# Combining the first two chunks of rows between the last shared units instead of behind them

**Trace summary.** How to read it: one execution, slowest core, us unless ns; L and a number is a source line. 1 busy time by engine, 2 the same in 40 slices (tenths; PEclk the granted TensorE clock), 3 DMA queues, 4 the chain that set the end, 5 groups by cost and what they waited for, 6 DMA issues and landing times.

```text
span 360.6 us, 7177 instructions
## 1 busy us (share of the span) xinstructions
PE 270.6 (75%) x1832; PEld 213.6 (59%) x1833; DVE 274.4 (76%) x702; ACT 188.1 (52%) x455; POOL 213.6 (59%) x268
## 2 busy tenths in 40 slices
PE   3544778999988879798876570998898989899300
PEld 2234557888877658586665450776676767677200
DVE  1569665696999899797859698598878778787691
ACT  1636673666736164453707370575556656665363
POOL 7084077658656777969666664015655565478581
PEclk9957899999999989989695686799999999999855
DMA  7996000101020202011030012011221112100713
GB/s 233 417 412 231 3 0 2 60 0 60 0 59 0 88 0 73 15 57 34 3 88 30 28 36 60 25 37 55 61 63 53 58 55 74 48 25 0 234 30 87
DMA packets 20935, 26.09 MB, mean 72 GB/s; under 512 B 2831, under 2 KB 16918, under 8 KB 20914
## 3 DMA queue, kind: packets, MB, share of 16 engines
q1 hardware_dynamic: 17568, 20.81, 17.4%
q0 software_dynamic: 2496, 4.27, 3.4%
q10 hardware_dynamic: 850, 0.76, 0.7%
HBM read 11.73 MB, written 15.01 MB: 74 GB/s over the span
## 4 chain that ended last, share of the span: by engine, by line
PE 36%; DVE 18%; POOL 16%; issue 14%; ACT 10%; DMA 3%; ACTq 1%; SPq 1%; DVEq 0%; POOLq 0%
POOL routed_rows L497 6%; PE ps L1367 5%; PE ps L1316 4%; PE ps L1366 4%; PE ps L1317 3%; PE ps L1318 3%; ACT dt L720 3%; PE ps L1210 3%; PE ps L1361 2%; POOL E L455 2%; PE ps L1227 2%; DMA hid<-in_hidden 2%; DVE cum L810 2%; PE ps L1330 2%; DVE hidT L1149 2%
## 5 line engine op out<-in xcount | busy, mean ns | idle before, releaser
L526 POOL DMA_INDIRECT routed_results<-cum,idc x46 | 48.9, 1063 | 17.8 <-issue 17.5
L1367 PE MATMUL ps<-w2p,U 128*128 (+1 forms) x248 | 48.8, 277 | 0.0
L1366 PE MATMUL ps<-w2p,V 128*128 (+1 forms) x248 | 45.9, 224 | 0.0
L1037 DVE TENSOR_TENSOR V<-dt,U 128x512 f16<-128x512 f32 x62 | 43.9, 708 | 2.1
L1035 DVE CAST U<-dt 128x512 f16<-128x512 f32 x62 | 27.3, 440 | 16.5 <-PE ps L1367 12.3
L497 POOL DMA_INDIRECT routed_rows<-rows,posu x32 | 32.1, 1002 | 11.7 <-issue 7.3
L720 ACT ACTIVATE dt<-ps,bcur 128x256 f32<-128x256 f32 x92 | 36.2, 483 | 0.6 <-PE ps L1318 0.6
L455 POOL TENSOR_TENSOR E<-E,DI 128x512 f32<-128x512 f32 x16 | 21.9, 1390 | 21.2 <-ACT E L630 21.2
L1210 PE MATMUL ps<-R,Bm 128*128 128x256 f32 x128 | 31.9, 406 | 1.3 <-ACT Bm L623 1.3
L1316 PE MATMUL ps<-xh,sc 128*128 128x256 f16 x92 | 25.6, 278 | 8.5 <-issue 6.0
L623 ACT COPY Bm<-R 32x512 f32<-32x512 f32 x32 | 19.7, 615 | 22.9 <-POOL R L432 22.3
(11 more groups left out here) (213 smaller groups left out, 792.4 us busy)
## 6 DMA issues: line engine op xcount, KB each, us to landing
routed_rows<-Pm SPq DMA_DIRECT2D x13, 660.0 KB, 14.2
cum<-routed_rows SPq DMA_DIRECT2D x23, 132.0 KB, 2.1
w1r<-in_w SPq DMA_DIRECT2D x9, 256.0 KB, 2.7
w2r<-in_w SPq DMA_DIRECT2D x9, 256.0 KB, 3.0
hid<-in_hidden SPq DMA_DIRECT2D x4, 256.0 KB, 5.1
cosT<-routed_results SPq DMA_DIRECT2D x2, 512.0 KB, 4.7
sinT<-routed_results SPq DMA_DIRECT2D x2, 512.0 KB, 6.7
out<-hidT SPq DMA_DIRECT2D x4, 256.0 KB, 2.3
```

The lines of the kernel that those rows point to most:

```text
L526: gp.indirect_dma_start(out=yk, out_offset=bass.IndirectOffsetOnAxis(ap=idc[:, par, s:s + 1], axis=0), in_=yr[:, par, s, :], in_offset=Non ...
L1037: v.tensor_tensor(gl[:, par, w], g[:, par, w], gh[:, par, w], ALU.subtract).then_inc(s_gl, 1)
L1366: te.matmul(Ob[par][:, s, 0, :], gl[:, par, c0:c0 + P], w2e[:, f, 0:P], start=False, stop=False)
L1367: m = te.matmul(both, gh[:, par, c0:c0 + P], w2e[:, f, :], start=False, stop=(f == FC - 1))
```

**Starting point.**

| | us |
|---|---|
| Time, median of 3 runs | 360.89 (360.88 to 361.15) |
| Profiled execution, span from first to last instruction | 360.6 |
| DVE busy | 274.4 (76%) |
| TensorE matmul busy | 270.6 (75%) |
| GpSimd busy | 213.6 (59%) |
| ACT busy | 188.1 (52%) |
| From 342.0 to 347.0: DVE, ACT, GpSimd, TensorE busy | 4.83, 1.34, 3.26, 0.00 |
| From 347.0 to 352.0: DVE, ACT, GpSimd, TensorE busy | 4.48, 4.29, 4.07, 0.00 |

**Reference program.**

```python
h_shared = _gelu(xf @ shared_w1 + shared_b1) @ shared_w2 + shared_b2
routing = jax.nn.softmax(xf @ router_w + router_b, axis=-1)
sel_w, sel_idx = jax.lax.top_k(routing, 2)
sel_w = sel_w / (jnp.sum(sel_w, axis=-1, keepdims=True) + 1e-09)
...                                    # combine: sel_w at the chosen experts
for e in range(8):
    h = _gelu(xf @ exp_w1[e] + exp_b1[e])
    y = h @ exp_w2[e] + exp_b2[e]
    residual = residual + combine[:, e:e + 1] * y
out = h_shared + residual
x = _layernorm(x + out)                # x is xf, the layer's input
```

**Patch.** In the lists of ACT, DVE and GpSimd the loop over units stops after unit 26, units 27 and 28 follow as before, and the parts of the combination are then placed before, between and behind units 29 and 30. `spread_rows` and `finish_rows` are the bodies of the former loops, given names. No instruction is added or dropped on any engine; TensorE's list and SyncE's are the same.

```diff
+TAIL = NU - 4
...
-            units(pool, unit)
+            units(pool, unit, TAIL)
...
-            weigh_second(0)
-            for c in range(NCH):
-                if c + 1 < NCH:
-                    weigh_second(c + 1)
+            def spread_rows(c):
                 w = slice(4 * c, 4 * c + 4)
                 pool.wait_ge(s_fmv, 4 * c + 4)
                 gp.tensor_tensor(frs[:, w], fmv[:, w, 1], epsl[:, :], ALU.add).then_inc(s_frs, 1)
                 pool.wait_ge(s_frs, 2 * c + 1)
                 gp.tensor_tensor(frs[:, w], frs[:, w], half[:, :], ALU.pow).then_inc(s_frs, 1)
+
+            for n in range(TAIL, NU - 2):
+                unit(n, n % 2)
+            weigh_second(0)
+            weigh_second(1)
+            unit(NU - 2, (NU - 2) % 2)
+            spread_rows(0)
+            weigh_second(2)
+            unit(NU - 1, (NU - 1) % 2)
+            spread_rows(1)
+            weigh_second(3)
+            spread_rows(2)
+            spread_rows(3)
...
-            units(act, unit)
+            units(act, unit, TAIL)
...
-            weigh_first(0)
-            weigh_first(1)
-            for c in range(NCH):
-                if c + 2 < NCH:
-                    weigh_first(c + 2)
+            def finish_rows(c):
                 act.wait_ge(s_fnm, c + 1)
                 for t in range(4 * c, 4 * c + 4):
                     ac.activation(acc[:, t, :], acc[:, t, :], ACT.Identity, scale=frs[:, t:t + 1],
                                   bias=fnm[:, t:t + 1]).then_inc(s_fin, 1)
+
+            for n in range(TAIL, NU - 2):
+                unit(n, n % 2)
+            weigh_first(0)
+            unit(NU - 2, (NU - 2) % 2)
+            weigh_first(1)
+            unit(NU - 1, (NU - 1) % 2)
+            weigh_first(2)
+            finish_rows(0)
+            weigh_first(3)
+            for c in range(1, NCH):
+                finish_rows(c)
...
-            units(dve, unit)
+            units(dve, unit, TAIL)
...
-            for c in range(NCH):
-                combine(c)
-                if c > 0:
-                    shift(c - 1)
-            shift(NCH - 1)
+            for n in range(TAIL, NU - 2):
+                unit(n, n % 2)
+            combine(0)
+            unit(NU - 2, (NU - 2) % 2)
+            combine(1)
+            shift(0)
+            unit(NU - 1, (NU - 1) % 2)
+            combine(2)
+            shift(1)
+            combine(3)
+            shift(2)
+            shift(3)
...
-def units(engine, unit):
+def units(engine, unit, end):
...
-    for n in range(LOOP1, NU):
+    for n in range(LOOP1, end):
         unit(n, n % 2)
```

**Forecast.** The prediction took DVE, combining the four chunks almost without a pause, to set the end where the change acts. Its terms, 0.84 + 1.0 - 1.0 = +0.84 us on 360.9, gave 361.7 us, range 360.4 to 362.9.

**Outcome.** Change in run time: +0.49%.

| | us |
|---|---|
| Kernel before, median of 20 runs | 362.05 (360.88 to 364.33) |
| Kernel after, median of 20 runs | 363.86 (361.94 to 365.87) |
| Ratio | 1.0049, 95% interval 1.0031 to 1.0067: 1.1 to 2.4 us slower |

What follows compares the result with a forecast made beforehand.

Steps and rivals of the forecast that it cites:

- Nothing starts earlier: Before DVE's first chunk addition: ACT and DVE still wait for chunk 0 to land, so combining can start no earlier.
- The results enter DVE's path: DVE's busy stretch between the chunks: two results of 0.42 us each, for units 29 and 30, add 0.84 us.
- The gain at the first pair: DVE's first pair: GpSimd weighs chunk 0 earlier, so about 1.0 us of the 1.46 us excess comes back.
- The collisions of the additions: GpSimd's additions for units 29 and 30 beside DVE's additions: up to 0.72 us each, 1.0 us taken for both.
- The step that failed: On GpSimd: the moved additions are ahead of the weights or powers that DVE waits for; no separate size given.
- the band of 0.2%: Whole kernel time: the outcome within 0.2%, given chance 0.30, beside 0.13 for faster and 0.57 for slower.

**Why the direction was right and the size was wrong.**

**The main cause.** The change takes no work away and starts nothing on DVE earlier. It moves the last steps of two shared units (a DVE result and a GpSimd addition each) from the time in which the engines waited for the chunk loads into the stretch in which DVE combines the chunks without a pause. That stretch, from DVE's first chunk addition to its last shift, grew from 14.45 to 15.84 us. With both moved steps cut to 8 of 128 columns it was 13.44 us; 0.68 of that fall came from a shorter first pair of additions, since chunk 1 landed later in that run. Behind the first pair the moved work costs 1.72 us: 13.64 us with the change, 11.92 with both steps cut. Cut alone, the additions took 1.20 off the stretch and the results 0.52.

The two traces give this account of DVE's steps, in us, each from its start to the start of the next. A pair is the two additions of a chunk, a shift the short product (128x4 numbers) that needs the power from GpSimd:

| step on DVE | before | after | difference |
|---|---|---|---|
| first pair of additions | 2.96 | 2.20 | -0.76 |
| results of units 29 and 30, in the stretch | 0 | 0.65 | +0.65 |
| second pair | 1.50 | 1.84 | +0.34 |
| third pair | 1.59 | 1.84 | +0.25 |
| statistics of chunks 1 and 2, with the wait for the power behind them | 2.13 | 2.34 | +0.21 |
| first shift | 0.77 | 0.93 | +0.16 |
| second shift, with the wait for ACT behind it | 0.37 | 0.92 | +0.55 |
| all others | 5.13 | 5.12 | -0.01 |
| sum | 14.45 | 15.84 | +1.39 |

In the trace after, DVE waited for ACT only ahead of the first pair, so ACT's new order does not show in the rest of the stretch.

**Nothing starts earlier: right.** The prediction said that ACT and DVE still wait for chunk 0 to land. From the issue of its load to DVE's first addition it took 5.59 us before and 5.61 after.

**The results enter DVE's path: right.** They were put at 0.84 us, twice the busy time of 0.42. Start to start they take 0.31 and 0.34, since the next instruction overlaps the end of each, so the term was 0.65.

**The gain at the first pair: right, a little smaller.** About 1.0 us of 1.46 was forecast to come back, 0.76 did. It is real where nothing eats it: with only GpSimd's weighing of the first two chunks moved ahead of both additions, the stretch was 13.72 us. With the whole of GpSimd's new order and the other lists as before it was 14.57, so there the gain was used up by the second addition, which then met DVE's third pair.

**The collisions of the additions: right, but put too high.** The forecast had 1.0 us for the two moved GpSimd additions running beside DVE's; the pairs grew by 0.34 and 0.25, in sum 0.59.

**The step that failed: the shifts were left out of the sum.** The prediction said in words that the additions stand ahead of the powers and weights that DVE waits for, and gave that no price. The powers came later, DVE waited 0.21 us more behind its statistics, and the shifts grew by 0.16 and 0.55, in sum 0.92 us. The terms that the prediction did have came to 0.65 + 0.59 - 0.76 = 0.48, so most of the 1.39 is the term that it left out. Its sum came out at +0.84 because the terms that it did have were put too high on balance. 0.48 us alone is 0.13% of the time, which is inside the band of 0.2% that it set apart from slower, so the right direction was partly luck. A shift is short by itself, 0.13 us, but GpSimd goes straight on from the power that releases the shift to a weighing of 1.03 us, and the shift ends only when that does. In the old order the second shift came after that weighing had ended; the moved addition pushed the power and the weighing back onto it. With GpSimd's new order, and ACT's and DVE's lists as before, the second shift took 0.80 us; with the second addition then put ahead of the powers it took 0.13. Cutting the addition to 8 columns was not enough: it still took 0.60 us, and the shift 0.80. With GpSimd's weighings of chunks 2 and 3 cut to 8 columns the two shifts took 0.21 and 0.20 us instead of 1.01 and 1.00, and the stretch was 14.25. The trace of before had the price in view: of its first two shifts one took 0.84 us and the other 0.13.

These costs overlap, so they don't add up to the loss: 1.20 for the additions, 0.52 for the results and 1.59 for the weighings is more than all that was lost. The loss is what is left after the gain of 0.76 at the first pair; cutting the additions also shortens the time for which the shifts are held; and one shift was held before the change too.

That a short DVE instruction waits out a GpSimd one agrees with the Trainium skill, "SBUF — State Buffer", section "SBUF: two separate sides": DVE and GpSimd share a pair of ports that is an exclusive lock; where a DVE instruction has two inputs in SBUF and the GpSimd instruction reads SBUF, the one that starts second waits for the whole instruction of the other. The trace agrees for the shift, which reads two operands from SBUF: it started 0.04 us after the weighing and ended 0.02 us after it.

**The range.** The predicted 361.7 us set out from 360.89, the median of three runs of the kernel before; those three are the lowest of the 20 runs whose median is 362.05. The measured 363.86 lies above the range's end of 362.9 for two reasons: the loss was about 1.8 us instead of 0.8, and the base lay 1.16 us higher. Either by itself would have left the time inside (360.89 + 1.81 = 362.70, 362.05 + 0.84 = 362.89). Of the loss, 1.39 us is shown in the stretch; the rest, about 0.4, is within the interval and was not traced to anything. The stretch is from one trace of each kernel, and how far it varies between executions is not shown: in the kernels in which GpSimd weighs chunk 0 early, the first pair took 2.14 to 2.19 us in six traces and 1.49 in a seventh.

**What to carry to other kernels.**

Before moving work between two queues of instructions, ask in what time it ran: the two results and additions here had cost nothing, because their engines waited for a load (5.59 us from the load's issue to the first addition with them, 5.61 without). When an engine's step in a busy stretch releases a step on another engine, price also what that one then holds up, to the next round of the loop. And where two engines hold each other up, a short instruction on the critical path is to be priced at the length of the long one that starts just before it on the other engine: 1.0 us for the shift here, not 0.13.

**What the runs showed of the hardware.**

A later arrival of chunk 1 made the first pair, and with it the stretch, shorter. In the run in which both moved steps were cut to 8 columns, GpSimd began to weigh chunk 1 only 2.46 us after chunk 0 (1.91 in the kernel after), so DVE's second addition was already running: the pair took 1.49 us instead of 2.17, and it was GpSimd's weighing that was drawn out, from 1.04 to 1.26. Which of the two engines started first decided whether DVE lost 0.68 us or GpSimd 0.22.

DVE's statistics did not stretch beside GpSimd: in the kernel after, the four of a chunk took 0.87 us with GpSimd idle (chunk 0) and 0.87 beside a power of 1.04 us (chunk 1).
